# Linear attention over four batches: from one batch after another to a pipeline in which each batch's chunks carry the work of its neighbours

## The chip, the cores and the metric

One core of one Trainium2 chip (trn2) runs the whole program. The metric is the device time of one execution in microseconds (us), the median of several runs; lower is better.

## The reference

A token embedding, then a linear attention with decay (the part that is changed), then a softmax attention and a routed mixture of experts. Cut to what matters:

```python
h = jnp.take(table, tokens, axis=0) + bias           # B = 4 sequences of T = 512, D = 256
x = layernorm(h)                                      # linear attention, H = 16 heads, DK = 8, DV = 16
q, k, v = x @ Wq, x @ Wk, x @ Wv
gk = log_sigmoid(x @ Wgk1 @ Wgk2 + bgk2) / 16
# per head, step over t:  S = S * exp(gk_t) + k_t v_t ;  o_t = (q_t * DK**-0.5) S
o = o * rsqrt(mean(o * o) + eps) * gnw                # per head
o = o * silu(x @ Wg)
h = h + o @ Wo
h = h + ffn(layernorm(h))                             # softmax attention, then 8 experts, top 2
```

## The kernel before

The kernel is written engine by engine: each engine has its own program, in a fixed order written out by hand, and the engines meet at semaphores. There are four stages, one after another, each a block that all engines enter together: `linear_attention`, `softmax_attention`, `routing`, `experts`. The change is to the first, with some of its side work moved into the second.

`linear_attention` computes the recurrence in chunks of P = 128 tokens, TT = 4 chunks a batch, B = 4 batches. For a batch, TensorE (PE) first transposes the normalised tokens (L329), projects the low-rank gate (L334, L344), queries and keys (L334), values (L351) and output gates (L334). ScalarE (ACT) moves results out of PSUM and makes the exponentials; VectorE (DVE) makes the decay sums (L480 to L484), the scaled queries and keys (L490 to L499), and the queries separated by head (`qx`, L501). GpSimd (POOL) makes the inverse deviations (L232).

Then come the chunks. For chunk t, PE computes the scores of four groups of four heads (`scores`, L369, into PSUM banks 0 to 3), DVE masks each group's scores (L528, one instruction of 128x512 for each group) into `att`, and PE multiplies `att` with the values (L398, 4 groups of 4 heads). Beside it PE makes the chunk's contribution to the state (L389), DVE adds it up (L534, L537), and PE adds the carried part (L406). The order in PE's program is: state product of t, scores of t+1, value products of t, carried part of t. The scores of t+1 for group g wait until DVE has masked group g of chunk t, since they go to the same bank. Nothing of another batch lies between these.

After the chunks of batch b: ACT squares the results (L315), PE averages them by head (L413), ACT makes 1/rms (L301 a logarithm, L304 an exponential, each with a table load), DVE multiplies (L574, L575), PE projects the output (L420), DVE adds it to `h` (L581). PE does the transposes and all projections of batch b+1 between L413 and L420. So all of one batch's projections stand in a row, and all of its chunks stand in a row.

Beside all this, the 32 raw slots of the experts' gate and up weights (352 KB each) are loaded by DMA from the start and are split into two halves of 16 bits: ACT scales one and rounds it (L291, L295), POOL takes the rest (L224). Eight slots are split in each batch, during its chunks.

In `softmax_attention` a loop of turns u = -2 to 7 works on eight groups of heads; POOL stacks queries and keys of turn u+2 (L686 to L698) and makes small factors (L669 to L680) that DVE's L1135 and L1202 wait for.

## Time and profile before

| | us |
|---|---|
| median of 3 runs | 861.56 (861.39 to 873.77) |
| the profiled execution | 858.62 |
| its span from first to last instruction | 856.8 |
| linear attention, until its last DVE instruction | 251.3 |
| softmax attention, routing, experts | the rest |

PE is busy 78% of the span, DVE 53%, ACT 44%, POOL 37%; TensorE's mean granted clock is 0.881. In the rows below a stretch or a start is given in us from the span's start, "PE 45.23 (x280)" is busy time and number of instructions, and PEclk is the granted clock as a share of 2.4 GHz: 1.00 is 2.4 GHz and 0.50 is 1.2 GHz. A PE group printed as busy from end to end can contain waits between its matmuls, since their ends are modelled.

### The profile page before, as it was taken

The numbers are of one execution on the slowest core, as the hardware profiler recorded it, in microseconds if no ns is written. First come the engines' busy times: TensorE is split into PE (matmuls) and PEld (weight loads), VectorE is DVE, ScalarE is ACT, GpSimd is POOL, SyncE is SP. The second block draws the span as 40 slices with busy tenths as digits, with TensorE's granted clock in tenths as the row PEclk, the third lists the DMA queues.
The fourth block names the chain that finished last, engine by engine and source line by source line (L and its number), as shares of the span: only waits on it lengthen the run. The fifth ranks groups of instructions, "written<-read, shape, count | busy, mean of one in ns | idle before, by whom it ended". The sixth has DMA issues, their size and how long they took to land. (4 is left out here: it accounts for less than half of the span.)

```text
span 856.8 us, 15797 instructions
## 1 busy us (share of the span) xinstructions
PE 669.3 (78%) x5571; PEld 442.1 (52%) x5572; DVE 454.2 (53%) x865; ACT 374.8 (44%) x680; POOL 318.2 (37%) x377
## 2 busy tenths in 40 slices
PE   0788889778857677787887877402999999999995
PEld 0354555545534344453544534301677777777774
DVE  2273763837646477558548432486444444444442
ACT  0554547436432456655656545354333333333331
POOL 3443050320607132351341300146355655555553
PEclk9967969779788599999999888655999999999999
DMA  7950000000000000001000112172132222222322
GB/s 205 391 207 1 1 1 1 1 0 1 2 1 1 1 2 2 2 2 53 6 2 25 52 26 75 59 152 75 23 48 38 39 47 37 45 41 37 48 38 26
DMA packets 32466, 38.81 MB, mean 45 GB/s; under 512 B 8240, under 2 KB 26304, under 8 KB 32416
## 3 DMA queue, kind: packets, MB, share of 16 engines
q1 hardware_dynamic: 22912, 25.78, 9.7%
q0 software_dynamic: 9504, 12.35, 8.5%
q8 instruction: 33, 0.54, 0.3%
q14 instruction: 17, 0.14, 0.1%
HBM read 28.59 MB, written 9.45 MB: 44 GB/s over the span
## 5 line engine op out<-in xcount | busy, mean ns | idle before, releaser
L1567 PE MATMUL psum<-w_gate_up,scratch 128*128 x936 | 148.2, 315 | 1.1 <-DVE scratch L1617 1.0
L1171 DVE TENSOR_REDUCE scratch<-psum 128x2 f16<-128x768 f32 (+3 forms) x88 | 93.8, 1126 | 44.6 <-PE psum L922 44.4
L1567 PEld LDWEIGHTS psum<-w_gate_up,scratch 128*128 128x128 f16 x936 | 91.0, 98 | 49.2 <-issue 2.8
L784 ACT ACTIVATE scratch<-psum 128x1024 f32<-128x1024 f32 (+1 forms) x96 | 85.2, 887 | 38.8 <-PE psum L949 38.5
L224 POOL TENSOR_TENSOR w_gate_up<-w_gate_up 128x704 f16<-128x704 f32 x32 | 48.7, 1522 | 141.2 <-ACT w_gate_up L295 141.2
L1545 PE MATMUL psum<-scratch 128*128 x663 | 78.8, 273 | 2.2 <-DVE scratch L1645 2.2
L1600 ACT ACTIVATE scratch<-psum 128x352 f32<-128x352 f32 x78 | 36.1, 463 | 91.4 <-PE psum L1567 91.4
L1636 DVE SCALAR_TENSOR_TENSOR scratch<-psum,scratch 128x352 f32<-128x352 f32 x78 | 40.9, 525 | 64.6 <-ACT scratch L1600 64.6
L686 POOL TENSOR_TENSOR scratch<-scratch 128x256 f32<-128x256 f32 x32 | 23.2, 725 | 130.4 <-DVE scratch L1161 130.3
L1522 POOL DMA_INDIRECT out_y<-scratch,target x39 | 63.1, 1619 | 17.9 <-issue 11.3
L1545 PEld LDWEIGHTS psum<-scratch 128*128 128x128 f16 x663 | 64.6, 98 | 9.8 <-issue 2.5
L1498 POOL DMA_INDIRECT scratch<-weights,pick x39 | 37.1, 951 | 87.0 <-DVE scratch L1627 86.4
L941 PE MATMUL psum<-scratch 64*128 64x512 f16 (+3 forms) x256 | 36.6, 326 | 31.5 <-ACT scratch L784 28.1
L1608 ACT ACTIVATE scratch<-psum 128x640 f16<-128x640 f32 x39 | 27.4, 703 | 77.0 <-PE psum L1578 77.0
L369 PE MATMUL psum<-scratch 32*128 32x256 f32 x256 | 47.4, 568 | 15.7 <-DVE scratch L528 7.9
L1643 DVE TENSOR_TENSOR scratch<-psum,scratch 128x640 f16<-128x640 f32 x39 | 32.2, 825 | 38.5 <-ACT scratch L1609 38.5
L528 DVE TENSOR_TENSOR scratch<-psum,const 128x512 f32<-128x512 f32 x64 | 40.8, 684 | 16.9 <-PE psum L398 16.3
L963 PE MATMUL psum<-scratch 128*32 128x256 f32 (+3 forms) x512 | 47.9, 471 | 0.0
L1493 POOL DMA_INDIRECT scratch<-tokens,source x39 | 38.5, 987 | 18.8 <-issue 11.3
L369 PEld LDWEIGHTS psum<-scratch 32*128 32x128 f32 x256 | 26.9, 248 | 33.9 <-DVE scratch L528 20.7
L915 PE MATMUL psum<-scratch 64*128 64x128 f16 (+3 forms) x256 | 32.7, 313 | 14.6 <-DVE scratch L1171 14.6
L884 PE MATMUL psum<-scratch 128*128 128x384 f16 x192 | 40.0, 354 | 4.4 <-DVE scratch L1146 2.9
(216 smaller groups left out, 1227.7 us busy)
## 6 DMA issues: line engine op xcount, KB each, us to landing
w_gate_up<-in_wg SPq DMA_DIRECT2D x16, 352.0 KB, 10.2
w_gate_up<-in_wu SPq DMA_DIRECT2D x16, 352.0 KB, 11.0
n<-in_wd SPq DMA_DIRECT2D x40, 128.0 KB, 2.4
tokens<-n SPq DMA_DIRECT2D x4, 512.0 KB, 3.2
out_y<-h SPq DMA_DIRECT2D x4, 512.0 KB, 4.1
n<-in_wd SPq DMA_DIRECT2D x16, 64.0 KB, 2.4
scratch<-tokens,source POOLq DMA_INDIRECT x39, 2.8
scratch<-weights,pick POOLq DMA_INDIRECT x39, 2.3
```

The costliest lines, as they stand in the source:

```text
L224: eng.tensor_tensor(halves[:, 1, :], raw, halves[:, 0, :], ALU.subtract).then_inc(sem["wlo"], 1)
L369: m = eng.matmul(ps[:, g, :].rearrange("p (j n) -> p j n", j=HPG)[:, :, i * SUB:(i + 1) * SUB], k[32 * g:32 * g + 32, t, :], qx[32 * g:32 ...
L528: eng.tensor_tensor(att[:, g, :, :], ps[:, g, :].rearrange("p (j n) -> p j n", j=HPG), spread(c("upto"), 1, HPG), ALU.mult).then_inc(sem[" ...
L784: eng.activation(pT[:, g // 2 % 2, 2 * i:2 * i + 2, 0:w], ps[:, slot:slot + 2, 0:w], ACT.Exp)\
L884: m = eng.matmul(ps[:, project_bank(v, t), 0:3 * UH * HD], n1T[:, k, i, t * P:(t + 1) * P], w[:, k, j, :, v % 2, :], start=k == 0 and i == ...
L963: m = eng.matmul(ps[32 * j:32 * j + 32, OUT, kt * P:T], va[:, u % 3, kt, h * (HD + 1):h * (HD + 1) + 32], pT[:, level % 2, j, at:at + T - ...
L1171: eng.tensor_reduce(mxn[:, :, a0:a0 + n, t], of_heads, AX.X, ALU.max, negate=True).then_inc(sem["mx"], 1)
L1493: eng.indirect_dma_start(out=xin[:, j % 2, :], out_offset=None, in_=s.tokens, in_offset=bass.IndirectOffsetOnAxis(ap=s.source[:, j:j + 1], ...
L1522: eng.indirect_dma_start(out=s.out, out_offset=bass.IndirectOffsetOnAxis(ap=s.target[:, j:j + 1], axis=0), in_=y[:, j % 2, :], in_offset=N ...
L1545: m = eng.matmul(ps[:, 7, 0:D], hT[:, a, q, :], s.wd[:, bass.ds(e * len(HC) + q, 1), b, :].rearrange("p a n -> p (a n)"), start=q == 0 and ...
L1567: m = eng.matmul(ps[:, 2 * u + which, 0:HH], xT[:, r, a, k, :], w[:, bass.ds(e * KC + k, 1), b, u * HH:(u + 1) * HH] .rearrange("p a n -> ...
L1636: eng.scalar_tensor_tensor(half, ps[:, 2 * u + 1, 0:HH], 1 / W_SCALE, half, ALU.mult, ALU.mult)\
```

## The change

1. The batches are a pipeline. In the iteration p, the chunks of batch p run; between them stand the projections of batch p+1, the mean squares and output projection of batch p-1, and the transposes of batch p+2. Four buffers become double (`qx`, `ka`, `kb`, `vz`, and `qi`, `dec`, `sg`); `state` keeps all four chunk states; the results are copied out of PSUM to `oS` (ACT), so that the square and the normalisation no longer read PSUM. Banks 6 and 7 are shared by all the work between.
2. Within a chunk, the scores of all four groups stand in a row behind one wait for all four masks of the chunk before, and the value products of all four groups in a row; the state products stand ahead of them and no longer alternate with the masks on DVE.
3. POOL adds the embedding bias (batches 1 to 3) and makes `qi`, which DVE did.
4. Only 16 of the 32 weight slots are split in linear attention, four in each batch; the other 16 hold the doubled buffers. Their slots are loaded in `softmax_attention` by the same DMA queue (SP) that moves the small shifts (L727) there, and are split by POOL alone, two in each turn u = -1 to 6.
5. Four constant tables for the routing are loaded at the end of softmax attention instead of at the start.

The order on each engine, and the new side work:

```diff
+        # PE (tensor)
+        for p in range(B):
+            pre, post, two = p + 1 < B, p > 0, p + 2 < B
+            if pre and post: gate_low(p + 1)
+            outer(p, 0); weighted(p, 0)
+            if pre and post: gate_up(p + 1)
+            outer(p, 1); scores(p, 1); outer(p, 2)
+            if post: mean_squares(p - 1, 0); mean_squares(p - 1, 1)
+            weighted(p, 1); scores(p, 2); carried(p, 1)
+            if not post: transposes(1, 1); transposes(1, 0); gate_low(1); gate_up(1)
+            elif pre: queries(p + 1); keys(p + 1)
+            weighted(p, 2); scores(p, 3); carried(p, 2)
+            if not post: queries(1); keys(1)
+            if pre: values(p + 1, 0); values(p + 1, 1)
+            weighted(p, 3); carried(p, 3)
+            if post: outputs(p - 1, 0); outputs(p - 1, 1)
+            if pre: gates(p + 1, 0); gates(p + 1, 1)
+            if two: transposes(p + 2, 1); transposes(p + 2, 0)
+            if pre: scores(p + 1, 0); keys_up(p + 1)
+        # then mean_squares(3, k), outputs(3, 0), outputs(3, 1)
+        def scores(b, t):
+            if t == 0:
+                eng.wait_ge(sem["qx"], b + 1)
...
+            if t or b:
+                eng.wait_ge(sem["att"], (b * TT + t) * G)
+            for i, k in enumerate((ka, kb)):
+                for g in range(G):
...
+        # DVE (vector)
+            masked(p, 0); own_state(p, 0)
+            if pre and post: gate_bias(p + 1)
+            own_state(p, 1); own_state(p, 2); masked(p, 1)
+            if not post: moments(1); layernorm(1); masked(0, 2); gate_bias(1)
+            if two and not post: moments(2)
+            if pre: decay_sums(p + 1)
+            if two and post: moments(p + 2)
+            if post: masked(p, 2)
+            if pre: queries_and_keys(p + 1)
+            else: first_moments()
+            masked(p, 3)
+            if post: normalise(p - 1)
+            if pre: queries_by_head(p + 1)
+            if post: add_outputs(p - 1, 0); add_outputs(p - 1, 1)
+            if two: layernorm(p + 2)
+            if pre: gate(p + 1, 0); gate(p + 1, 1)
+            else: first_normalised()
+        # then normalise(3), add_outputs(3, 0), add_outputs(3, 1)
+        # ACT (scalar), iterations with post and pre
+            low_rank(p + 1); high_half(4 * p); log_sigmoid(p + 1); log_squares(p - 1)
+            high_half(4 * p + 1); exponentials(p + 1); one_over_rms(p - 1)
+            values_out(p + 1, 0); values_out(p + 1, 1); high_half(4 * p + 2); results_out(p)
+            high_half(4 * p + 3); tanh(p + 1, 0); tanh(p + 1, 1); squares(p); x_out(p + 2); keys_out(p + 1)
+        # POOL (gpsimd)
+            add_bias(p + 2); low_half(4 * p); low_half(4 * p + 1); deviations(p + 2)
+            carried_queries(p + 1); low_half(4 * p + 2); low_half(4 * p + 3)
-        o.after(eng.memset(ka[:, :, SUB:P], 0.0))
-        o.after(eng.memset(vz[:, :, :, 1:3, :], 0.0))
+        o.after(eng.memset(ka[:, :, :, SUB:P], 0.0))
+        for b in range(2):
+            o.after(eng.memset(vz[:, b, :, :, 1:3, :], 0.0))
 softmax_attention, gpsimd:
+        def weight_halves(n):
+            if n % RAW == 0:
+                eng.wait_ge(s.raw_in[n // RAW], 16 * RAW)
...
+            o.after(eng.tensor_scalar(raw, raw, W_SCALE, None, ALU.mult))
+            o.after(eng.tensor_copy(halves[:, 0, :], raw))
+            o.after(eng.tensor_tensor(halves[:, 1, :], raw, halves[:, 0, :], ALU.subtract))
...
             if has_after(u):
                 for t in range(TT):
                     stacks(u + 2, t)
+            if -1 <= u < U - 1:
+                for n in range(2):
+                    weight_halves(X * KC + 2 * (u + 1) + n)
 softmax_attention, sync:
+        s.load_raw_experts(eng, range(X * KC, X * KC + RAW))
         for u in range(-1, U):
             if has_next(u):
                 shifts_in(u + 1)
+            if u % 2 and u < 5:
+                at = X * KC + (u + 3) // 2 * RAW
+                s.load_raw_experts(eng, range(at, at + RAW))
```

The orders of the engines are set down here with several calls on a line; the calls and their order are those of the changed file. `outer` is the state product (L389 before), `weighted` the value products (L398), `carried` the carried part (L406), `masked` the masks (L528), `own_state` L534 and L537.

## Rows read from the trace of the kernel before

**Rows 1.** Busy time by engine in the periods of batches and in two parts of one.
```profile
core 0: us, PE busy (x) PEld busy (x) DVE busy (x) ACT busy (x) POOL busy (x), PEclk, DMA share, GB/s
98.98:153.55 54.57, 45.23 (x280) 27.91 (x281) 31.56 (x60) 28.34 (x42) 13.45 (x10) 0.81 0.00 1
44.50:99.00 54.50, 47.39 (x280) 29.27 (x281) 30.71 (x58) 28.33 (x42) 16.09 (x14) 0.75 0.18 70
208.06:251.30 43.24, 31.78 (x234) 20.69 (x234) 24.79 (x47) 18.42 (x25) 14.23 (x11) 0.76 0.00 1
98.98:130.50 31.52, 25.35 (x214) 16.71 (x215) 20.95 (x42) 12.36 (x17) 13.45 (x10) 0.68 0.00 1
130.50:153.50 23.00, 19.88 (x69) 11.19 (x67) 10.56 (x18) 15.98 (x25) 0.00 (x0) 1.00 0.00 1
```

**Rows 2.** Timeline of TensorE through the second batch: start, us, line, count, wait before.
```profile
104.11 3.98 PE L369 MATMUL psum<-scratch 32*128 32x256 f32 x16
108.02 1.92 PE L398 MATMUL psum<-scratch 128*32 128x128 f32 x32
116.58 0.71 PE L406 MATMUL psum<-scratch 128*128 128x128 f32 x4
117.13 0.60 PE L389 MATMUL psum<-scratch 128*128 128x256 f32 x2
127.03 2.86 PE L398 MATMUL psum<-scratch 128*32 128x128 f32 x32 [1.77 <-DVE scratch L528]
138.47 3.70 PE L334 MATMUL psum<-scratch,n 128*128 128x512 f32 x8 [1.46 <-ACT scratch L301]
153.58 1.15 PE L369 MATMUL psum<-scratch 32*128 32x256 f32 x16 [1.07 <-DVE scratch L501]
156.22 0.63 PE L381 MATMUL psum<-const,scratch 128*128 128x128 f32 x4 [1.49 <-DVE h L581]
```

**Rows 3.** Linear attention by line and shape: busy, mean ns, idle before and releaser.
```profile
L224 POOL TENSOR_TENSOR w_gate_up<-w_gate_up 128x704 f16<-128x704 f32 x32 | 48.7, 1522 | 141.2 <-ACT w_gate_up L295 141.2
L528 DVE TENSOR_TENSOR scratch<-psum,const 128x512 f32<-128x512 f32 x64 | 40.8, 684 | 16.9 <-PE psum L398 16.3
L301 ACT ACT_TABLE_LOAD x4 | 5.1, 1283 | 0.1
```

**Rows 4.** Stretches of four us in and after the chunks, with the granted clock.
```profile
104.00:108.00 4.00, 3.99 (x17) 2.33 (x16) 1.85 (x4) 2.55 (x4) 2.49 (x2) 0.50 0.01 4
124.00:128.00 4.00, 2.23 (x20) 1.82 (x18) 3.01 (x7) 0.00 (x0) 0.90 (x1) 0.50 0.00 0
136.00:140.00 4.00, 2.54 (x6) 1.00 (x7) 0.75 (x1) 3.96 (x5) 0.00 (x0) 1.00 0.00 0
```

**Rows 5.** DVE lines L568, then L450: ns shortest/median/longest, first and last start.
```profile
L568 DVE TENSOR_SCALAR n<-h,moments,factors x4: 412/413/1714, 233.8 to 236.4; 128x256 f32<-128x256 f32 x4
L450 DVE TENSOR_TENSOR h<-h,n x4: 1224/1681/1805, 14.7 to 167.4; 128x1024 f32<-128x1024 f32 x4
```

**Rows 6.** Timeline of the last batch's end in linear attention.
```profile
230.65 1.10 PE L398 MATMUL psum<-scratch 128*32 128x128 f32 x32
235.25 1.09 ACT L315 ACTIVATE scratch<-psum 128x512 f32<-128x512 f32 x2 [1.48 <-PE psum L406]
243.87 6.59 PE L420 MATMUL psum<-n,scratch 128*128 128x256 f32 x16 [5.93 <-DVE scratch L575]
```

**Rows 7.** Timeline of the start, up to the first batch's scaled queries.
```profile
13.74 0.91 DVE L444 MEMSET scratch<- 128x1024 f32 x1 [0.28 <-DVE scratch L443]
37.33 1.28 ACT L272 ACT_TABLE_LOAD   x1
39.81 0.69 DVE L490 SCALAR_TENSOR_TENSOR scratch<-psum,scratch 128x512 f32<-128x512 f32 x1 [3.43 <-ACT scratch L273]
```

**Rows 8.** Who waited for whom in softmax attention; there, DVE's normalisation L1135.
```profile
POOL scratch L686 <- DVE scratch L1161: 130.3, 10, 30.7
DVE scratch L1157 <- POOL scratch L698: 5.1, 5, 1.6
DVE n L1202 <- POOL scratch L680: 3.6, 2, 2.1
L1135 DVE TENSOR_SCALAR n<-h,moments,factors x28: 399/408/584, 283.7 to 528.5; 128x256 f32<-128x256 f32 x28
```

More of the change, by code:

```diff
@@ L97, in shape_constants @@
     ]
-    return packed(parts), packed(first), packed([(n, a.astype(np.float16)) for n, a in half])
+    return packed(parts), packed(first), packed(late), packed([(n, a.astype(np.float16)) for n, a in half])
 def packed(parts):
@@ new lines, in queries, with keys, values @@
+        def queries(b):
+            if b == 1:
+                eng.wait_ge(sem["zb"], 2)
+            if b >= 2:
+                eng.wait_ge(sem["ln"], (b - 2) * KC + 1)
+            project(b, "q", s.gwq, P, "qp")
+        def keys(b):
+            if b >= 2:
+                eng.wait_ge(sem["ln"], (b - 1) * KC)
+            project(b, "k", s.gwk, P, "kp")
+        def values(b, half):
+            if b and half == 0:
+                eng.wait_ge(sem["qd"], b + 1)
+            if b and half == 1:
+                eng.wait_ge(sem["kst"], b + 1)
+            for t in (2 * half, 2 * half + 1):
+                for k in range(KC):
+                    m = eng.matmul(ps[:, bank(("v01", "v23")[half], b), t % 2 * D:(t % 2 + 1) * D],
+                                   xT[:, k, t * P:(t + 1) * P], s.wvg[:, k, 0:D], start=k == 0, stop=k == KC - 1)
+            m.then_inc(sem["vp"], 1)
@@ L421, in outputs @@
                                    s.gwo[:, k, :], start=k == 0, stop=k == KC - 1)
[L422 to L437 removed]
+            m.then_inc(sem["yp"], 1)
@@ L439, in _ @@
+        for k in range(KC):
+            mean_squares(B - 1, k)
+        outputs(B - 1, 0)
+        outputs(B - 1, 1)
     @block.vector
```

668 lines of the change are left out of this document (431 added, 237 removed).

## The prediction

> **What bounds the kernel now.** I read three views in this order: busy time by stretch for one batch, TensorE's timeline through it, and the granted clock in short stretches. The first shows four batches in line: a period is 54.5 us, three times over, and the last takes 43.24 [rows 1]. In none is an engine full: PE 45.2 us, DVE 31.6, ACT 28.3, POOL 13.5 of 54.6. What the reader is to see is that the period falls into two parts. In the 31.5 us of the chunks (98.98 to 130.50) PE and DVE hand a PSUM bank to and fro; in the 23 us after (130.50 to 153.50) PE projects at full clock with 19.9 us of work, while DVE has only 10.6.
>
> The second view shows that PE's busy time in the chunks is mostly no work. The four groups' scores take 1.15 us when nothing is in their way, and 3.98 us as the scores of a later chunk, where each group waits for DVE's mask [rows 2]. DVE has 16 masks of 0.68 us in a batch and idles for PE's value products 16.3 us over the stage [rows 3]: each waits for the other in turn. The third view adds that the chunks run at granted clock 0.50 (1.2 GHz), the projections at 1.00 (2.4 GHz), the latter even in a stretch where PE is busy only 2.54 of 4 us [rows 4]. So the value products take 1.92 us in the chunks and 1.10 us at full clock [rows 2, 6].
>
> Real PE work of a batch at 2.4 GHz: scores 4 x 1.15 = 4.6, value products 4 x 1.10 = 4.4, carried parts 3 x 0.71 = 2.1, state products 3 x 0.60 = 1.8, keys' transposes 0.6, all else 19.9: together 33.4 us [rows 1, 2, 6]. DVE has 31.6, of which the bias (1.7) and `qi` (estimated 0.7, as half-width copies by the masks' rate) go to POOL: 29.2. These two are the floors of a period; today's is 21 us above the higher one.
>
> **The change part by part: a middle batch (p = 1, 2).** I follow both programs in their new order from the end of `scores(p, 0)`, at full clock, with each wait. The gate's low rank and three masks overlap; value products of chunk 0 end at 3.5, the second scores at 6.3. The state products wait for DVE's state sums, which stand behind `gate_bias`: 0.3 us idle. DVE masks chunk 1 only behind all three state sums, from 8.2 to 10.8, so mean squares and value products of chunk 1 cost PE 1.1 us of waiting and end at 11.2. Scores 2 and carried 1 end at 13.0, queries and keys at 16.6. DVE has meanwhile done decay sums and moments and masks chunk 2 until 17.8 (0.5 us idle for PE), then queries and keys of p+1 until 21.0, mask 3 until 23.6; PE's values come out at 23.7, value products and carried 3 at 25.5. The output projection waits for `normalise` until 26.7 (1.2 us idle) and ends at 30.3, gates at 33.9. Transposes of p+2 need bank 6, that is the tanh and DVE's `gate` behind the last gate projection: 1.3 us idle. The next scores end at 37.4. Sum: 33.4 + 4.4 of waits = 37.8 us.
>
> To this I add three things I can't place exactly. First, the SBUF contention: one DVE instruction with all operands in SBUF took 1.71 us beside POOL's L224, its three sisters 0.41; and the bias addition took 1.68 in the median against 1.22 at its shortest [rows 5]. Today POOL's 1.52 us instructions stand beside masks, which read PSUM; the change spreads four of them and the bias over a period in which `queries_by_head`, `layernorm` and `normalise` run. Bounds 0 (no meeting) and four blocks of 1.3 = 5.2 us; I take 1.5, as POOL is busy about a quarter of the period. Second, the clock: the short waits leave PE 33 of 38 us busy, denser than the stretch that kept 1.00 [rows 4], but a dip after the DVE-paced start is possible: bounds 0 and 12 us (below); I take 1.2. Third, handovers that I have rounded down, 1.0. A middle batch is then 41.5 us against 54.5.
>
> The Trainium skill (GPSIMD Engine Reference, section 8, Key points) says that GpSimd shares its SBUF interfaces with VectorE and contends with instructions in a two-port mode or with two SBUF inputs; the 1714 ns row agrees. By it the masks and the PSUM-reading products are spared, and the cost would be at the lower end, 0 to 2 us.
>
> ACT loses four weight slots and two of its four table loads a batch (1.28 each [rows 3]) and gains two copies; at 28.3 of 54.6 before it is no bound. POOL loses four of eight slots (6.1 us) and gains the bias and `qi` (3): 10.5 us of 41.5. Neither is ahead of anything late except through the order; the one new place, `results_out` behind `normalise` (ACT holds until 26.7), delays only a slot and the tanh, which PE reaches at 32. Extra buffers, the double banks and the late constants cost no path.
>
> **First batch.** The memset of `vz` is doubled on the starting path: +0.91, and `ka` +0.3 [rows 7]. The exponentials no longer stand behind the last values, and the table load lies before the wait: `qd` at 38.3 instead of 39.8; the heads' queries move behind the keys. Net: scores 0.9 us earlier (bounds -2.5 and +1.2). Its period is mostly serial, as batch 1 is normalised within it (moments, deviations, layernorm, transposes, gate, sigmoid, queries and keys, then mask 3 behind them): by the same walk 47 us, against 54.5.
>
> **Last batch.** The chunks need 20 us instead of the 27 from 208.06 to 235.2, then comes the output projection of batch 2 (5 us with its wait), a copy and a slot, and the same tail as today: squares, mean, logarithm, exponential, product, projection, 16 us from 235.25 to 251.3 [rows 1, 6]. Together 42.5 against 43.2.
>
> Stage end: first scores end at 45.4; + 47 = 92; + 2 x 41.5 = 175; + 42.5 = 217.5, against 251.3: **34 us saved**.
>
> **Softmax attention.** POOL gets 16 slots. Its subtraction is 1.52 us [rows 3]; scaling and rounding are estimated from its width at 1.0 each, so 3.6 us a slot, 7.2 a turn, 58 in all. It is hidden: POOL idled 130 us there for the next queries alone, up to 30.7 at once [rows 8]. What could be late is the factors behind the slots: they would come 7 us later, but DVE uses them some 14 us after they are ready today. One meeting is visible: DVE's first normalisation starts at 283.7 [rows 8], when POOL would be at its first slots; up to four blocks of 1.3. Bounds 0 and +5, I take +2. The loads are 5.6 MB spread over five turns, behind the shifts in their queue: 0 to +1. ACT's and PE's work there doesn't change.
>
> Sum: -34 + 2 = -32 us. Of the profiled 858.62 this leaves 826.6; of the median, which is 2.9 higher, 829.5.
>
> **The rivals.**
> *A, likeliest (0.66):* as worked out, 829.5; own range 815 (periods at 38, nothing added, first batch 45) to 842.
> *B (0.15): the chunk pieces stay at 1.2 GHz.* Then the 13.5 us of chunk work double to about 25, projections stay at 20, waits 4: 49 us a period. Gain 3 x 5.5 + 1 - 2 = 16: 845. For it: every chunk stretch was at 0.50. Against: full-size projections now lie between all pieces.
> *C, slower (0.05): PE never leaves 1.2 GHz.* All 33.4 us double: 67 and a few waits hidden, at 54.5 a period x 3: +37, 896. It decides from the point where PE's share s at 1.2 GHz makes 33.4 + 33.4 s + 4.4 equal 54.5, s = 0.5; for over 2% it needs s = 0.67. The place is the middle of the period, where the 1 us waits lie. Against: the stretch with 2.54 of 4 us busy stayed at 1.00 [rows 4]. The Trainium skill (TensorE: Matmul & The Clock Gate, "HAM oscillation") warns of just this, gaps between bursts that put the clock down again each time; the trace agrees for today's chunks.
> *D (0.08): the moved slots hold up the turns.* If each of eight turns were delayed by 3 to 4 us, by blocked DVE instructions or late factors, +28: 857, no change. For it: DVE already waits 5.1 and 3.6 us for POOL [rows 8]. Against: these waits are for stacks and factors outside the moved work.
> *E (0.06): better than 815*, if the walk is too careful in the first batch and the tail.
>
> **How the numbers follow.** About 2%, 17 us, is what a measurement of this kernel can tell from no change; the border lies at 844. Faster: A, E and half of B, 0.80. Within: half of B and D with little else, 0.14. Slower: C and 0.01 of accidents, 0.06. The range 814 to 848 leaves out E, C and D, 0.2 together.
>
> **What would show it.** Right: the linear attention ends near 217; periods of 40 to 43 us between the first scores of batches 1, 2, 3; granted clock above 0.9 there; the scores of four groups in 1.2 us without a wait inside; masks back to back at 0.65; no new wait on POOL in softmax attention, whose length stays within 3 us of 294. Wrong: PEclk 0.50 in the chunk pieces (B, C), L1135 or L1202 longer than 0.6 us and turns stretched (D), or DVE full at over 36 us a period, which would mean contention was undersized.

## The result, and the profile after

| us | before | after |
|---|---|---|
| median | 861.82 (four runs) | 815.52 (814.09 to 818.41) |
| ratio after / before, 95% interval | | 0.944 (0.935 to 0.952) |
| the profiled execution | 858.62 | 814.09 |
| its span, mean granted clock | 856.8, 0.881 | 812.3, 0.912 |
| linear attention, until its last DVE instruction | 251.3 | 204.6 |
| all that follows it | 607.3 | 609.5 |

The change is faster by 46.3 us in the medians (the medians alone give a ratio of 0.946). Of the four runs before, 873.77 us is a slow one, and the ratio in the table is from fast runs only. In the profiled pair it is 44.5: linear attention ends 46.7 us earlier, and the rest takes 2.2 us more.

Busy time by stretch, after. The four stretches run from the first scores of one batch to those of the next, the last one to TensorE's first work in softmax attention; they answer to [rows 1].

```profile
45.97:91.80 45.83, 36.82 (x265) 20.02 (x265) 32.38 (x64) 17.84 (x29) 12.82 (x13) 0.85 0.00 1
91.80:128.83 37.03, 34.94 (x280) 20.79 (x279) 30.17 (x56) 21.14 (x35) 12.90 (x12) 1.00 0.01 1
128.83:162.00 33.17, 32.46 (x272) 19.24 (x271) 26.43 (x43) 19.15 (x31) 7.64 (x6) 1.00 0.01 1
162.00:204.96 42.96, 30.96 (x255) 20.09 (x254) 25.29 (x46) 20.32 (x29) 8.13 (x7) 0.88 0.00 1
```

Three periods of 54.5 us have become 45.8, 37.0 and 33.2. In the middle two the clock is 1.00 from end to end, and PE is busy 34.9 of 37.0 and 32.5 of 33.2 us: PE is hardly ever idle there. The last period has hardly moved (43.0 for 43.5, as the old one lasts from 208.06 until PE's first transposes at 251.52).

TensorE's timeline through the second batch, after, to lay beside [rows 2]. L506 are the scores, L534 the value products, L438 projections, L470 the values, L559 the mean squares, L570 the output projection, L433 transposes.

```profile
91.80 1.15 PE L506 MATMUL psum<-w_gate_up 32*128 32x256 f32 x16
...
95.80 1.10 PE L534 MATMUL psum<-scratch,w_gate_up 128*32 128x128 f32 x32
98.52 1.15 PE L506 MATMUL psum<-w_gate_up 32*128 32x256 f32 x16
...
101.48 1.10 PE L559 MATMUL psum<-scratch,n 128*128 128x512 f32 x2 [0.27 <-DVE scratch L750]
102.51 1.91 PE L534 MATMUL psum<-scratch,w_gate_up 128*32 128x128 f32 x32
104.34 1.15 PE L506 MATMUL psum<-w_gate_up 32*128 32x256 f32 x16
105.96 3.60 PE L438 MATMUL psum<-scratch,n 128*128 128x512 f32 x8
109.89 2.42 PE L534 MATMUL psum<-scratch,w_gate_up 128*32 128x128 f32 x32 [0.33 <-DVE scratch L740]
112.24 1.15 PE L506 MATMUL psum<-w_gate_up 32*128 32x256 f32 x16
113.87 3.62 PE L470 MATMUL psum<-n,scratch 128*128 128x256 f32 x16
...
119.68 3.72 PE L570 MATMUL psum<-n,scratch 128*128 128x256 f32 x16 [0.52 <-DVE scratch L760]
123.24 3.60 PE L438 MATMUL psum<-scratch,n 128*128 128x512 f32 x8
126.67 0.60 PE L433 MATMUL psum<-const,scratch 128*128 128x128 f32 x4
128.25 0.66 PE L433 MATMUL psum<-const,scratch 128*128 128x128 f32 x4 [0.97 <-DVE scratch L731]
```

Every scores group takes 1.15 us, where the later chunks had 3.98. Between the scores of one chunk and its value products stands work of another batch, and in that time DVE masks. What is left of the hand-over are two value products that take 1.91 and 2.42 us instead of 1.10, since they catch up with the masks, and one wait of 0.33 us for a mask. With the waits for the state sums (0.27), the normalisation (0.52) and the gate (0.97), PE waits 2.1 us in the period.

The groups by line and shape, after, from the start to 205 us; they answer to [rows 3].

```profile
L740 DVE TENSOR_TENSOR scratch<-psum,const 128x512 f32<-128x512 f32 x64 | 39.6, 681 | 5.6 <-PE psum L506 5.4
L235 POOL TENSOR_TENSOR w_gate_up<-w_gate_up 128x704 f16<-128x704 f32 x16 | 25.6, 1597 | 63.9 <-ACT w_gate_up L348 63.9
```

DVE's idle time for PE ahead of the masks has gone from 16.3 to 5.4 us. A mask is as long as before (681 for 684 ns), POOL's subtraction a little longer (1597 for 1522).

The two ends of the stage, after: first a pair of instructions at the start (beside [rows 7]), then PE's tail (beside [rows 6]) and the granted clock in two stretches of it.

```profile
35.24 2.36 POOL L241 TENSOR_TENSOR h<-h,n 128x1024 f32<-128x1024 f32 x1
35.48 2.68 DVE L684 SCALAR_TENSOR_TENSOR scratch<-scratch 128x512 f32<-128x512 f32 x1 [3.38 <-ACT scratch L310]
...
184.80 5.28 PE L570 MATMUL psum<-n,scratch 128*128 128x256 f32 x16 [2.70 <-DVE scratch L760]
198.79 5.11 PE L570 MATMUL psum<-n,scratch 128*128 128x256 f32 x16 [6.01 <-DVE scratch L760]
```

```profile
184.00:188.00 4.00, 3.20 (x8) 2.58 (x9) 0.71 (x2) 2.55 (x4) 0.51 (x1) 0.57 0.00 0
196.00:200.00 4.00, 1.21 (x3) 1.03 (x4) 2.66 (x4) 0.30 (x1) 0.00 (x0) 0.50 0.00 0
```

At the start the bias addition, now on POOL (L241), stands beside DVE's first decay step (L684), which lasts 2.68 us; the same line takes 0.68 at 103.65. DVE's instruction ends at 38.16, 0.56 us after POOL's. In the tail the output projection takes 5.28 and 5.11 us behind waits of 2.70 and 6.01, against 3.72 in the middle.

Softmax attention after: who waited for whom (beside [rows 8]), then one of the moved weight slots on POOL.

```profile
POOL scratch L929 <- DVE scratch L1422: 96.6, 11, 23.1
DVE scratch L1418 <- POOL scratch L941: 4.9, 5, 1.6
DVE n L1463 <- POOL scratch L923: 3.7, 2, 2.2
```

```profile
240.17 1.97 POOL L948 TENSOR_SCALAR w_gate_up<-w_gate_up 128x704 f32<-128x704 f32 x1
242.21 0.77 POOL L949 CAST w_gate_up<-w_gate_up 128x704 f16<-128x704 f32 x1
243.07 1.52 POOL L950 TENSOR_TENSOR w_gate_up<-w_gate_up 128x704 f16<-128x704 f32 x1
```

POOL's idle time falls from 130.3 to 96.6 us, and DVE's two waits for POOL are what they were (5.1 and 3.6 before). A slot takes 4.5 us. One thing did change on DVE: its normalisation (L1135 before, at most 0.58 us for one instruction) takes up to 1.68 us as L1396 after, with the same median of 0.41.

### The profile page after: what moved, and what is told of

It reads as the page before. It is cut to its first block and busy times, and to the rows that moved or that the text cites. A ratio compares the mean times of both kernels' runs of the same rounds, so it can differ in the third digit from the quotient of the medians.

```text
span 812.3 us, 15852 instructions
## 1 busy us (share of the span) xinstructions
PE 639.3 (79%) x5567; PEld 417.5 (51%) x5568; DVE 458.7 (56%) x855; ACT 350.8 (43%) x652; POOL 376.0 (46%) x420
## 5 line engine op out<-in xcount | busy, mean ns | idle before, releaser
L1432 DVE TENSOR_REDUCE scratch<-psum 128x2 f16<-128x768 f32 (+3 forms) x88 | 93.8, 1125 | 42.7 <-PE psum L1183 42.5
L1785 POOL DMA_INDIRECT out_y<-scratch,target x39 | 63.2, 1621 | 17.8 <-issue 11.3
L929 POOL TENSOR_TENSOR scratch<-scratch 128x256 f32<-128x256 f32 x32 | 23.2, 724 | 96.6 <-DVE scratch L1422 96.6
L1202 PE MATMUL psum<-scratch 64*128 64x512 f16 (+3 forms) x256 | 37.2, 332 | 31.1 <-ACT scratch L1045 28.0
L235 POOL TENSOR_TENSOR w_gate_up<-w_gate_up 128x704 f16<-128x704 f32 x16 | 25.6, 1597 | 63.9 <-ACT w_gate_up L348 63.9
L1224 PE MATMUL psum<-scratch 128*32 128x256 f32 (+3 forms) x512 | 49.9, 488 | 0.0
L1176 PE MATMUL psum<-scratch 64*128 64x128 f16 (+3 forms) x256 | 32.2, 309 | 15.1 <-DVE scratch L1432 15.1
L438 PE MATMUL psum<-scratch,n 128*128 128x512 f32 (+1 forms) x80 | 41.4, 660 | 2.5 <-ACT scratch L299 2.5
L1029 ACT ACTIVATE scratch<-psum 128x512 f16<-128x512 f16 x64 | 34.9, 603 | 16.5 <-PE psum L1158 16.1
```

The costliest lines, as they stand in the source:

```text
L438: m = eng.matmul(ps[0:n, bank(at, b), :], w[:, k, :], xT[:, k, :], start=k == 0, stop=k == KC - 1)
L1202: eng.matmul(ps[:, bank + r, at:at + T - kt * P], kT[half_rows(r), u % 2, a, kt * P:(kt + 1) * P], qT[half_rows(r), u % 2, a, kt * P:T], s ...
L1224: m = eng.matmul(ps[32 * j:32 * j + 32, OUT, kt * P:T], va[:, u % 3, kt, h * (HD + 1):h * (HD + 1) + 32], pT[:, level % 2, j, at:at + T - ...
L1432: eng.tensor_reduce(mxn[:, :, a0:a0 + n, t], of_heads, AX.X, ALU.max, negate=True).then_inc(sem["mx"], 1)
L1785: eng.indirect_dma_start(out=s.out, out_offset=bass.IndirectOffsetOnAxis(ap=s.target[:, j:j + 1], axis=0), in_=y[:, j % 2, :], in_offset=N ...
```

## The experiments

The question after this was not whether linear attention is shorter, but which part of the edit makes it so. Several measures run through all of it, so they stand here once: us from a run's own first scores to its first softmax transposes, and the periods in it.

| kernel | periods | sum |
|---|---|---|
| before | 54.45, 54.57, 54.48, 43.46 | 206.96 |
| after | 45.83, 37.03, 33.17, 42.96 | 158.99 |

Each of these is from one trace. How far such a number can be trusted is seen in the traces of other experiments that leave linear attention alone or touch only its start: the first period was 46.85 us in experiment 8 and 44.72 in 7, the second 37.05 and 37.04, the third 33.19 in both, the last 43.06 and 43.01. The middle periods are good to 0.1 us, the first to about 2.

**1. The order of rows alone, in the kernel before.**

```diff
                     eng.matmul(ps[:, 7, 0:D], ksT[:, t, :], v_of(t), start=True, stop=True).then_inc(sem["sp"], 1)
-                    scores(t + 1)
...                  # value products of t, all four groups
                     m.then_inc(sem["used"], 1)
+                if t < TT - 1:
+                    scores(t + 1)
```

> The kernel before, with one thing of the change: in a chunk the value products of t stand ahead of the scores of t+1, so each stands in a row; no pipeline. Theory 'fill' (the gain is other batches' work in PE's waits): the hand-over of PE and DVE stays, period 54.5 us to 52 or more, time 852 to 862. Rival 'rows' (the gain is the order within the chunk, since scores no longer wait for masks one group at a time): the chunk's cycle falls from 7.2 us to about 5, period 46 to 48, time 830 to 840. In both the chunks' granted clock stays at 0.50 to 0.7.

Measured: 861.52 us; periods 57.61, 54.45, 54.42, 41.32, sum 207.80. PE's timeline in the first batch, then POOL and DVE in the second:

```profile
72.49 2.86 PE L397 MATMUL psum<-scratch 128*32 128x128 f32 x32 [7.41 <-DVE scratch L529]
...
124.82 1.52 POOL L224 TENSOR_TENSOR w_gate_up<-w_gate_up 128x704 f16<-128x704 f32 x1 [0.96 <-ACT w_gate_up L295]
...
126.75 1.04 POOL L232 TENSOR_TENSOR scratch<-scratch,const 128x4 f32<-128x4 f32 x1
127.88 1.38 DVE L470 TENSOR_SCALAR scratch<-h,scratch 128x256 f32<-128x256 f32 x4 [4.90 <-issue]
```

The first three chunks do come faster, but the time reappears as one wait of 7.41 us ahead of the last value products. DVE's fourth mask stands behind its normalisation of the next batch (L470), which needs POOL's inverse deviations (L231, L232), and these stand in POOL's program behind all eight weight slots. So a second thing held the old chunks at 31 us: POOL's queue. The row order alone gives nothing: the time lies in the range of 'fill'. Both theories had the clock of the chunks wrong, which rose to 0.78 in the second batch (101.88 to 133.32) without any gain.

**2. The clock alone, in the kernel before:** two useless 128x512 matmuls a chunk, between the real ones (seven in a batch: three behind the state products, four behind the value products).

```diff
+                    for _ in range(FILL):          # FILL = 1; once more behind the value products
+                        eng.matmul(ps[:, 6, :], c("ident"), xT[:, 0, :], start=True, stop=True)
                     scores(t + 1)
```

> The kernel before, with two full-size matmuls without use (128x512, into the free bank 6) in each chunk, so that PE is denser where it waits for DVE. Rival 'clock' (the gain is that the chunk pieces run at 2.4 GHz): granted clock in the chunks rises from 0.68 to above 0.9, the pieces halve, and the period falls by 3 us or more in spite of 7 us (at 2.4 GHz) of added matmuls; time 845 to 852. Theory 'fill': the clock rises too, but the masks and their hand-overs still set the pace; period within 2 us of 54.5, or longer by what the filler takes; time 858 to 880.

Measured: 870.54 us, sum 215.05. The second batch's chunks by busy time, and PE's value products in them:

```profile
104.36:136.59 32.23, 24.78 (x229) 15.06 (x230) 21.87 (x42) 12.36 (x17) 13.46 (x10) 0.89 0.00 1
```

```profile
L401 PE MATMUL psum<-scratch 128*32 128x128 f32 x128 | 6.2, 312 | 3.2 <-DVE scratch L533 3.2
```

The clock rises from 0.68 to 0.89, the value products of the first three chunks take 1.10 us each instead of 1.92 to 1.95, and the chunks take 32.2 us instead of 31.5. What pins them is POOL's queue found in 1: DVE's normalisation waits 4.90 us for the deviations as before, and starts 26.0 us after the batch's first scores in both kernels (130.35 and 104.36 here, 124.99 and 99.01 before). PE only waits longer for the masks behind it, 3.22 us instead of 1.77. So raising the clock alone gives nothing in this kernel. What it would give without that queue this experiment can't tell, and the filler's own 8.5 us blur it besides.

**3. Placement alone, in the kernel after:** its buffers, engines and rows, but queries, keys and values of the next batch stand behind the last chunk instead of between the chunks.

```diff
-            elif pre:
-                queries(p + 1); keys(p + 1)
             weighted(p, 2); scores(p, 3); carried(p, 2)
-            if not post: queries(1); keys(1)
-            if pre: values(p + 1, 0); values(p + 1, 1)
             weighted(p, 3); carried(p, 3)
+            if pre: queries(p + 1); keys(p + 1); values(p + 1, 0); values(p + 1, 1)
```

DVE makes the queries and keys behind the fourth mask, to match.

> The changed kernel, with queries, keys and values of batch p+1 (7.2 us of PE) behind the last chunk in iterations 1 and 2 (and queries, keys and values so in 0 as well), and DVE's queries and keys behind the fourth mask; all else as changed. Theory 'fill': PE's waits for masks 2 and 3 come back, 2 to 3 us each, and the chain values, output, gates is longer: middle periods 37.0 and 33.2 become 42 to 45, time 826 to 835. Rival 'the double buffers and copies alone bring it': periods within 1.5 us, time 815 to 818.

Measured: 837.88 us; periods 53.86, 45.45, 39.35, 43.62, sum 182.28. PE's timeline in the second batch:

```profile
119.57 2.86 PE L534 MATMUL psum<-scratch,w_gate_up 128*32 128x128 f32 x32 [3.76 <-DVE scratch L736]
```

Where 3.60 us of projections stood in the kernel after, PE now waits 3.76 us for masks. Two moved pieces of 3.6 us, and DVE's copies of the queries and keys that go with them, cost 8.0, 8.4 and 6.2 us in the three periods and 23.3 over the stage. The time lies above the forecast of 826 to 835, and the middle periods on both sides of 42 to 45; the rival is out. In the first of the two middle periods the granted clock is 0.93, so part of its 8.4 us is the clock; in the second it stays at 1.00, and the 6.2 are not the clock. Half of what the change brings hangs on where these pieces and DVE's copies stand.

**4. Row order within the pipeline:** the scores of t+1 ahead of the value products of t, each group waiting for its own mask, as it was before.

```diff
-            if t or b:
-                eng.wait_ge(sem["att"], (b * TT + t) * G)
...
+                    if i == 0 and (t or b):
+                        eng.wait_ge(sem["att"], (b * TT + t - 1) * G + g + 1)
...
-            weighted(p, 1)
             scores(p, 2)
+            weighted(p, 1)
```

The same is done with chunk 3. The scores of chunk 1 stay behind the value products of chunk 0.

> The changed kernel, with the old order in chunks 1 to 3: scores of t+1 ahead of the value products of t, each group waiting for its own mask. Theory 'fill': the row order matters little once other work lies between; periods grow by 0 to 1.5 us, time 815 to 820. Rival 'rows': PE stalls inside the scores again, four times 0.65 us of masks for each of two chunks, and the next masks come later: periods grow by 4 us or more, time 828 or more.

Measured: 816.71 us; periods 46.08, 37.04, 33.18, 43.44. PE's timeline, chunk 2 of the second batch:

```profile
104.40 2.40 PE L506 MATMUL psum<-w_gate_up 32*128 32x256 f32 x16
106.73 1.10 PE L534 MATMUL psum<-scratch,w_gate_up 128*32 128x128 f32 x32
```

The scores now follow the masks (2.40) and the value products come freely (1.10); in the kernel after it is the other way round (1.91 and 1.15). Whichever is first carries the same delay. The sum is 159.74, 0.8 more than after, which is no more than the first period differs by itself. The order of scores and value products in point 2 of the change, with its single wait for four masks, is not shown to be worth anything once the pipeline is there.

**5 and 6. What small edits give without a pipeline.** In the kernel before, POOL makes the deviations of the next batch after four of eight slots (5); the same with the rows of experiment 1 (6).

```diff
...          # POOL; deviations(b + 1) no longer stands ahead of all slots of batch b + 1
             for n in range(b * X, (b + 1) * X):
-                if n == X * (B - 1) + X // 2:
-                    first_factors()
+                if n == b * X + X // 2:
+                    if b + 1 < B: deviations(b + 1)
+                    else: first_factors()
                 low_half(n)
```

> The kernel before, with one edit on POOL: the inverse deviations of batch b+1 stand behind four of batch b's eight weight slots, not behind all eight. In the trace of before, DVE's layer norm of the next batch waits 4.9 us inside the chunks, and the eight slots, 2.48 us each for ACT and POOL in turn, end just ahead of these factors. Theory 'slots' (part of the old period was set by the eight slots in a row, which the change halves): the chunks of batches 0 to 2 shorten by 3 to 5 us each, time 848 to 853. Rival 'no matter' (the wait only covers a bank that PE holds): the hand-over sets the pace, periods stay at 54.5 within 1 us, time 858 to 863.

> Both small edits on the kernel before: value products of t ahead of the scores of t+1, and the early inverse deviations; no pipeline. The row order alone left a wait of 7.4 us of PE for the mask behind the layer norm. Theory 'slots hide the row order': now the chunks' cycle of about 5.3 to 6.5 us holds for all four chunks and periods fall to 46 to 49, time 832 to 842. Rival: the order gains nothing even so, time as with the early factors alone, within 3 us.

Measured: 859.28 us, periods 52.27, 53.38, 52.38, 43.87, sum 201.90, for the deviations; 852.20 us, periods 51.21, 53.52, 51.75, 41.40, sum 197.88, with the rows too. Neither pair of forecasts holds. The deviations shorten the first three periods by 1.2 to 2.2 us, where 'slots' said 3 to 5 and its rival, in whose range the time lies, at most 1. With the rows, 46 to 49 us was forecast and 51 to 54 came, yet the time is 7.1 us below that of the deviations alone, where the rival said at most 3. So the two edits together take 9.1 us off the stage, where the rows alone lost 0.8 and the deviations alone gained 5.1: the rows gain something only once POOL's queue is out of their way. It remains a fifth of the change's 48.0 us.

**7. The bias addition at the start,** in the kernel after: POOL waits with it until DVE has made the first queries by head.

```diff
-        add_bias(1)
         carried_queries(0)
+        eng.wait_ge(sem["qx"], 1)
+        add_bias(1)
```

> The changed kernel, with POOL's bias addition for batch 1 behind the first heads' queries instead of ahead of the scaled queries. DVE's L684 at the start takes 2.68 us beside it, against 0.69 elsewhere. Theory 'shared port': L684 returns to 0.7 and everything behind moves 1.5 to 2 us earlier; first scores at 44.0 to 44.5 instead of 45.97. Rival 'the start is set by PE's slower clock there': L684 is shorter, the first scores stay within 0.5 us of 45.97.

Measured: 809.43 us; first scores at 44.16 instead of 45.97. Timeline of the start:

```profile
35.21 0.69 DVE L685 SCALAR_TENSOR_TENSOR scratch<-scratch 128x512 f32<-128x512 f32 x1 [3.38 <-ACT scratch L311]
...
44.18 2.38 POOL L241 TENSOR_TENSOR h<-h,n 128x1024 f32<-128x1024 f32 x1 [2.73 <-DVE w_gate_up L722]
```

DVE's instruction is back at 0.69 without POOL's 2.38 beside it. The start of the program differs between runs by more than this (first scores at 44.2 to 48.3 in the kernels of this study), so the 2.0 us of the instruction are shown, and the 6 us of the medians are not put down to it. In experiment 9, which has the same edit, the instruction takes 0.69 too and the first scores come at 46.59: that they come earlier by it is not shown.

**8. Softmax attention without the moved slots,** in the kernel after.

```diff
-            if -1 <= u < U - 1:
-                for n in range(2):
-                    weight_halves(X * KC + 2 * (u + 1) + n)
```

> The changed kernel without the split of the 16 late weight slots in softmax attention (their loads stay; in the last turn POOL only clears the slots). Part of the experts' weights is therefore missing. It prices the moved work: softmax attention grew by 2.5 us from before to after. Theory 'port': POOL's slots hold DVE's SBUF instructions up, so the stage returns to its old 293.4 us from its first to its last transposes, 2 to 3 us shorter than after. Rival 'the loads' (16 DMAs beside the shifts): the stage stays within 0.7 us of after.

Measured: 812.92 us. From PE's first transposes to DVE's last normalised tokens (L1463 after, L1202 before) softmax attention takes 292.96 us, against 295.30 after and 292.84 before. That fits 'port' and not 'the loads'. But experiment 7, with all slots in place, took 293.57, so one trace against one can't decide. What the slots cost there lies between 0.6 and 2.3 us.

**9 and 10. A better version.** After, with the bias late as in 7, the slots in turns 0 to 7 instead of -1 to 6, and in the last batch the normalisation of batch 2 ahead of mask 3 (9). With six useless matmuls ahead of the last output projection besides (10).

```diff
             else:
+                normalise(p - 1)
+            masked(p, 3)
+            if not pre:
                 first_moments()
-            masked(p, 3)
-            if post:
+            if post and pre:
                 normalise(p - 1)
...          # POOL in softmax attention
-            if -1 <= u < U - 1:
+            if u >= 0:
...          # experiment 10 only, in PE's program
+        eng.wait_ge(sem["att"], B * TT * G)
+        for _ in range(6):
+            eng.matmul(ps[:, 0, :], c("headmean"), xT[:, 0, :], start=True, stop=True)
         outputs(B - 1, 0)
```

> The changed kernel with three edits: the bias addition of batch 1 behind the first heads' queries; the late weight slots in turns 0 to 7 instead of -1 to 6; in the last iteration DVE's normalisation of batch 2 ahead of the fourth mask, in place of the first moments, which follow it. Theory: first scores 1.8 us earlier, the output projection of batch 2 starts 1.7 us earlier (183.1 instead of 184.8 in after's time), softmax attention 0 to 2 us shorter: 3 to 6 us below the changed kernel, 809 to 812. Rival: the tail edit gives nothing, as masks 3 then come later by what the normalisation came earlier: 811 to 814.

> The same, with six full-size matmuls without use (128x512, bank 0) on PE ahead of the very last output projection, in the 6 us in which it waits for DVE; the projection took 5.1 us there at the lower clock and 3.6 to 3.7 us elsewhere. Theory 'clock': granted clock stays at 1.00, the projection takes 3.6, 1 to 1.5 us below the same kernel without them. Rival 'the filler ends late': six take 5.1 us at 2.4 GHz and 10 at 1.2, so that the projection starts up to 4 us later: 0 to 3 us slower.

Measured: 813.42 us, ratio to before 0.938 (0.930 to 0.946), for 9; 810.25 us, 0.935 (0.927 to 0.944), for 10. The intervals overlap each other and that of the kernel after, so none of the three is shown to be faster than another; 9 lies above its forecast of 809 to 812 and within its rival's. PE's tail in 9, then in 10:

```profile
183.50 3.62 PE L571 MATMUL psum<-n,scratch 128*128 128x256 f32 x16
189.36 1.98 PE L560 MATMUL psum<-scratch,n 128*128 128x512 f32 x4 [2.24 <-ACT scratch L364]
197.35 6.10 PE L571 MATMUL psum<-n,scratch 128*128 128x256 f32 x16 [6.01 <-DVE scratch L761]
```

```profile
193.09 6.01 PE L639 MATMUL psum<-scratch,n 128*128 128x512 f32 x12
198.97 3.72 PE L571 MATMUL psum<-n,scratch 128*128 128x256 f32 x16
```

Both steps do in the trace what they were made for. The first projection loses its wait of 2.70 us and takes 3.62 instead of 5.28. The last takes 3.72 instead of 6.10, when PE is kept busy through its wait. But the squares ahead of it wait 2.24 us in 9 instead of 0.72, so part of the first gain is a wait moved: the last period is 41.85 us in 9 for 42.96, and 40.18 in 10. The clock did not stay at 1.00 in 10, as its theory said. It was lower right behind the wait of 2.24 us, where the squares took 3.03 us (1.98 in 9), stood at 0.69 in the stretch from 192 to 196, in which the useless matmuls run, and was back at 1.00 from 196 to 200.

**11 and 12. Both structures without any slot work in the stage.** Experiment 11 is 6 with all 32 slots left out, experiment 12 the kernel after without the 16 of linear attention.

```diff
         def low_half(n):
             raw, halves = ...
+            return
...
-            for n in range(b * X, (b + 1) * X):      # ACT, experiment 11; a return in experiment 12
+            for n in range(0):
```

> The kernel before with the row order and the early inverse deviations, and no weight slot split at all (their loads stay; the slots are cleared at the end of softmax attention, so the experts' weights are missing). It bounds what the change's row order and its fewer slots can give without a pipeline. Theory 'fill': periods stay at 48 us or more, since 23 us of projections and 26 us of chunks still follow one another; linear attention ends at 234 or later. Rival 'slots': periods fall to 44 or less and most of the 47 us is explained without the pipeline.

> The changed kernel without its four weight slots a batch in linear attention (cleared at the end of softmax attention, so half of the experts' weights is missing). It prices the contention that POOL's slots cause in the middle periods, which the prediction put at 1.5 us each. Theory 'off the path': L688 and L721, which take 1.83 and 2.94 us beside POOL, shorten, and the middle periods stay at 37.0 and 33.2 within 0.3 us. Rival 'on the path': they fall by 1 to 2 us each.

Measured: 849.17 us for 11, periods 50.63, 49.00, 50.11, 38.68, sum 188.42; 808.49 us for 12, periods 43.12, 35.90, 32.47, 41.90, sum 153.39. The chunks of 11's second batch by busy time, then PE's waits in them:

```profile
98.39:123.39 25.00, 19.78 (x204) 12.40 (x206) 20.00 (x42) 0.60 (x1) 1.28 (x2) 0.86 0.01 1
```

```profile
110.62 1.23 PE L404 MATMUL psum<-scratch 128*32 128x128 f32 x16 [0.94 <-DVE scratch L536]
...
117.05 1.67 PE L404 MATMUL psum<-scratch 128*32 128x128 f32 x16 [0.95 <-DVE scratch L536]
```

With POOL out of the way and the rows in order, the chunks take 25.0 us for their 20.0 of DVE work, at a granted clock of 0.86, and PE stands still in them. Projections behind them come to a period of 49, as 'fill' said. The pipeline brings it to 36. The sums then split the 48.0 us of the change:

| step | us |
|---|---|
| rows and early deviations, no pipeline (before to 6) | 9.1 |
| all slot work out (6 to 11) | 9.5 |
| the pipeline and what comes with it, no slots on either side (11 to 12) | 35.0 |
| slot work back, 16 slots (12 to after) | -5.6 |

The third line holds more than the place of the work: 12 also has the bias and `qi` on POOL (about 2.4 us of DVE a batch, by the forecast), the copies out of PSUM, the double buffers, and a clock of 1.00 where 11 has 0.86 in the chunks. No run takes these apart. Experiment 3, which keeps the buffers, the copies and POOL's share and loses 23.3 us, shows that most of it is placement; the 12 us or so that are left stay undivided.

The second and fourth lines are the price of the side work: 9.5 us for 32 slots in the order of 6, 5.6 for 16 after. Of the 5.6, 2.7 are in the first period, whose clock also differs (0.85 with slots, 0.92 without).

Timeline of POOL and DVE in the second batch of the kernel after, and then of DVE and PE at the same place in experiment 12:

```profile
104.36 1.22 DVE L685 TENSOR_TENSOR_SCAN scratch<-n,scratch 128x512 f32<-128x512 f32 x1
104.88 2.02 POOL L235 TENSOR_TENSOR w_gate_up<-w_gate_up 128x704 f16<-128x704 f32 x1 [5.92 <-ACT w_gate_up L348]
105.62 1.83 DVE L688 TENSOR_TENSOR scratch<-scratch 128x512 f32<-128x512 f32 x1
...
109.14 2.48 DVE L740 TENSOR_TENSOR scratch<-psum,const 128x512 f32<-128x512 f32 x4
```

```profile
102.01 0.69 DVE L689 TENSOR_TENSOR scratch<-scratch 128x512 f32<-128x512 f32 x1
104.40 2.48 DVE L741 TENSOR_TENSOR scratch<-psum,const 128x512 f32<-128x512 f32 x4
105.89 1.68 PE L535 MATMUL psum<-scratch,w_gate_up 128*32 128x128 f32 x32
```

One DVE instruction that meets POOL's subtraction is 1.14 us longer, the masks behind it start that much later (17.34 us after the batch's first scores instead of 16.21), and the period is 1.13 longer. That is the whole difference between 37.03 and 35.90, and 'on the path' holds for this instruction. In the same period the queries by head (L721) take 2.94 us beside POOL and 1.67 without, and nothing waits for that. The other middle period falls by 0.7, less than the 1 to 2 that were forecast.

## Why the prediction was right and wrong

The mechanism was the right one: rival A, PE no longer waiting for masks at half clock. What failed are terms of its sum. The saving was sized at 32 us and is 44.5 in the profiled pair. The difference lies in linear attention, whose end was forecast at 217.5 and came at 204.6. Counted, as the forecast counts, from the end of one batch's first scores to the next (the five terms add up to 217.9, and the forecast rounded on the way):

| term | forecast | measured | difference |
|---|---|---|---|
| first scores end | 45.4 | 47.1 | +1.7 |
| first period | 47 | 45.8 | -1.2 |
| middle period, p = 1 | 41.5 | 37.0 | -4.5 |
| middle period, p = 2 | 41.5 | 33.2 | -8.3 |
| last, to the last DVE instruction | 42.5 | 41.5 | -1.0 |

**The first failed step is "To this I add three things I can't place exactly".** The walk came within 0.9 us at every point. Behind the end of the first scores (92.95 in the trace) it put the end of chunk 2's masks at 17.8, the end of the values at 23.7, the start of the output projection at 26.7 and the end of the gates at 33.9; the trace has 18.7, 24.5, 26.7 and 33.9. Its sum was 37.8, the period 37.03. Of the 3.7 us laid on top, the clock (1.2) was not there, as it stayed at 1.00; the handovers (1.0) were not there beyond those walked; and the contention (1.5) is real at 1.1, by experiment 12, but lies inside the 37.03. It was paid for by waits that the walk had made too long: without it, in experiment 12, the output projection starts at 25.6 and the period is 35.90. That 26.7 and 33.9 were met to 0.1 us is therefore in part luck: two errors of about 1 us cancelled.

**The second failed step is "a middle batch (p = 1, 2)": one price for two different iterations.** In p = 2 the condition `two` is false. There are no transposes of a batch 4, which with their wait take from 126.67 to 128.83 in p = 1, 2.2 us; DVE has no moments ahead of mask 2, 0.6 us (the third chunk is 6.19 us in p = 2 and 6.77 in experiment 12's p = 1); and the held instruction costs PE nothing at that place, 1.1 us. It is held in p = 2 as well (L688, 1.83 us at 142.65), but without the moments the masks behind it come before PE has done queries and keys, and the value products run in 1.10 us at 146.53 without a wait. Together 3.9, the difference between 37.0 and 33.2. The diff showed the condition, and the walk should have been made twice.

**First batch.** Right within 1.2 us for the period. The first scores were to come 0.9 us earlier and came 1.4 later: the bounds were made from memsets and order, and the bias addition was priced only where it meets DVE in the middle of the stage. Its first meeting is at 35.24, on the starting path, +2.0. Experiment 7 takes it away. A second one stands in the first period, on which the forecast laid no contention either:

```profile
59.44 4.44 DVE L673 TENSOR_SCALAR scratch<-h,scratch 128x256 f32<-128x256 f32 x4 [1.67 <-POOL scratch L248]
61.76 0.47 PE L433 MATMUL psum<-const,scratch 128*128 128x128 f32 x1 [3.32 <-DVE scratch L673]
```

DVE's normalisation of batch 1 takes 4.44 us beside the bias addition of batch 2 and a slot on POOL (59.23 to 63.08); the same four instructions take 1.37 at 124.05. PE's transposes wait for it, 3.32 us (the first 1.0 of them before DVE has begun) and then 1.05. That the period still came in below 47 shows that the walk was too long elsewhere.

**Last batch.** Counted from the start of its scores, as 42.5 was, it took 42.6 (162.00 to 204.63). But the sum laid a period that counts from the start of its scores [rows 1] behind an end of scores, 1.15 too much. The tail of 16 us is still there.

**Softmax attention.** +2 forecast, +2.2 measured for all that follows linear attention (2.5 for the stage itself), and no new wait behind POOL. The meeting that the forecast named came: the first four instructions of L1396 take 3.79 us at 237.62 for 1.38 elsewhere. That it is what made the stage longer no run shows. The slot was mis-sized, 3.6 for 4.5 us, since scaling takes 1.97 and not 1.0; it is hidden as said. By experiments 7 and 8 the slots themselves cost 0.6 to 2.3 us.

**What my reading of before lacked.** I put the chunks' 31.5 us down to PE and DVE alone. Experiments 1 and 5 show a third partner, POOL's eight slots ahead of the deviations. It didn't harm the forecast, as I walked the new order and not the old one; a forecast for the rows alone from the same reading fails, as rival 'rows' of experiment 1 did, and as that of experiment 6 did even with the queue known.

**The rivals.** B (845), pieces at 1.2 GHz: no, 1.00 in both middle periods. C (896), PE falling back for good: no; the waits in the middle are at most 0.97 us. At the tail, though, waits of 2.70 and 6.01 us were followed by 5.28 and 5.11 us for a projection of 3.72, and a granted clock of 0.57 and 0.50. The Trainium skill (TensorE: Matmul & The Clock Gate, "HAM oscillation") warns of gaps between bursts of matmuls; the trace agrees at the tail. In the pipeline, with waits of at most 0.97 us, the clock stayed at 1.00. D (857), held turns: no, though its sign of L1135 above 0.6 us did show (up to 1.68 as L1396); the turns were not held up by it, as the stage grew by 2.5 us in all. A and E (better than 815) meet at what came: the median, 815.52, is at the very edge of A's own range, the profiled execution, 814.09, is beyond it, and the ratio of 0.944 makes 813 of the 861.56 before. But E's reason, a walk too careful in the first batch and the tail, is not it: the first period and the last are 1.2 and 1.0 us shorter than forecast, the middle two 12.8. E at 0.06 was too low, since two of the three additions rested on no row.

**Contention.** Forecast at 1.5 us a period with bounds 0 and 5.2. The periods with and without slots differ by 1.1 and 0.7 us (37.03 and 35.90, 33.17 and 32.47), which holds all of ACT's and POOL's slot work. In p = 2 the held L688 is felt later: the masks of chunk 3 start 20.8 us after the first scores instead of 20.0, and the output projection 26.1 instead of 25.5. A mask took 681 ns, no more than before, while instructions with all operands in SBUF were held. The trace agrees with the rule of the Trainium skill (GPSIMD Engine Reference, section 8, Key points), by which the conflict is with instructions that have two SBUF inputs or use a two-port mode; the 0 to 2 us that the forecast took from it held for the middle periods. At the start and in the first period, where it laid none, the bias addition alone held DVE for 2.0 us and, with a slot, for 3.1.

## What to carry to other kernels

When two engines hand a bank to and fro, look for a third that stands in the loop before pricing a reordering: here the small edits moved the wait or gave 9.1 us together, and work from other batches laid into the waits gave the rest. Walk a new hand-written order iteration by iteration, with each `if` evaluated, and then don't add reserves that no row asks for; let them widen the range instead. Work moved to GpSimd cost VectorE time here where it was already running when an instruction with all operands in SBUF came, so put it beside instructions that read PSUM.

## What was unexpected of the hardware

A VectorE instruction with its operands in SBUF was held for nearly the rest of a GpSimd instruction that had begun before it: 0.69 became 2.68 beside one of 2.36 us that had begun 0.24 us earlier, and 0.69 became 1.83 beside one of 2.02 that had begun 0.74 us earlier. In both cases the end of VectorE's was close to GpSimd's plus its own time (37.60 + 0.69 = 38.29 against 38.16; 106.90 + 0.69 = 107.59 against 107.45). The one that begins first seems to win. The decay scan (L685, 1.22 us, all operands in SBUF) was running when the second of these GpSimd instructions began at 104.88. The scan still took 1.22 us, as in experiment 12 without that neighbour, and GpSimd's took 2.02 instead of 1.52. The same pair stands in p = 2 (141.39 and 141.91) with the same lengths. That GpSimd waited for the scan is my reading of the lengths; no run isolates it.

TensorE's clock stayed at 1.00 through two whole periods although half of their pieces are small (32-row scores of 1.15 us, value products of 1.10) and waits of up to 0.97 us lie between them; one wait of 2.70 us was followed by 0.57 in the stretch from 184 to 188. What keeps the old chunks at 0.50 and these at 1.00 no run isolates. Useless matmuls raised the clock in both places where they were tried. In the old chunks that shortened nothing, as POOL's queue held them (experiment 2); ahead of the last output projection, which all else waited for, that projection took 3.72 us for 6.10 and the last period 40.18 for 41.85, in one trace each.
